# A GRU with logits on one core: the candidate products ahead of the reset products, with one signal, and the update gate signalled by a logits unit

## The chip, the cores and the metric

One core of one Trainium2 chip runs the whole program. The metric is the device time of one execution in microseconds (us), lower is better. Before the change it is 1211.37 us, the median of 3 runs (1210.36 to 1212.18).

## The reference, cut to what matters

2048 sequences of 50 tokens go through a GRU of width 128 (three gates: z update, r reset, and the candidate, called c in the kernel). The state after the last valid token is multiplied with the whole embedding table, 12501 rows of 128, which gives 2048 x 12501 logits in float32.

```python
x = emb_table[input_ids]
xp = jnp.einsum('bth,hk->btk', x, kernel) + b_i
def step(h, xt):
    rec = h @ rec_kernel + b_r
    xz, xr, xh = jnp.split(xt, 3, axis=-1)
    rz, rr, rh = jnp.split(rec, 3, axis=-1)
    z = jax.nn.sigmoid(xz + rz)
    r = jax.nn.sigmoid(xr + rr)
    hh = jnp.tanh(xh + r * rh)
    h_new = z * h + (1.0 - z) * hh
    return (h_new, h_new)
logits = last @ emb_table.T
```

## The kernel before, in words

Two things are made once. First the input products of every token of the vocabulary (x times the input kernel, 384 numbers per token) are computed and stored in HBM as `gate_table`. After that the input side of a step is a gather: one indirect DMA of GpSimd (POOL) fetches the 384 numbers of 128 sequences. A wide block needs four of them, a half block two, 800 in all.

The 2048 sequences are four lanes of 512. A **block** is one time step of a lane (512 wide), or of half a lane (256 wide). The 250 blocks stand in a fixed order, written in `schedule`:

- **Stage 1**, blocks 0 to 99: lanes 0 and 1 by turns, all wide, 400 gathers. No logits yet. The state product of a gate is one float32 matmul (two passes in the trace). In every fourth block a chunk of the embedding table is also transposed for later use.
- **Stage 2**, blocks 100 to 199: a wide block of lane 2, then a half block of lane 3, by turns, 300 gathers. One wide and one half block are called a **pair** below; there are 50. The state product of a gate is three float32r matmuls here: the state is split into a high and a low part (`state_hi`, `state_lo`), and the gate's product is high x high, high x low, low x high. PE also works at logits here.
- **Stage 3**, blocks 200 to 249: half blocks of lane 3, 100 gathers, with logits.
- **Tail**: the logits that are left, with no more steps.

A logits **unit** is three matmuls of 512 columns into one of the two banks of `x_ps`; it signals `s_unit`, and ScalarE (ACT) copies it out (in the tail VectorE, DVE, takes every second). In stage 2 a wide block has one unit in `front` of its candidate's transposes and one `behind` them; a half block has two in front and none behind.

Each engine runs its own list in order, and the lists meet only at semaphores. For one block:

- PE (`step`): transposes of the gathered r rows into `r_ps` (L440); r and c state products (L448, or L453, L454 and L457), each with a signal `s_rec`; the z rows and z state product, with a signal `s_z_in`; the front units; then a wait for `s_scaled`, and the transposes of the gathered c rows on top of what DVE left in `c_ps` (L440), with the signal `s_turned`; then the unit behind.
- ACT (`gate`): sigmoid of r (L590), sigmoid of z (L592), tanh of the candidate (L599). In half blocks the front units' copies (L582) stand between z and tanh (`early`), in wide blocks the two copies stand behind the tanh.
- DVE (`update`): r times the candidate's state product (L723, it signals `s_scaled`; called the scaling below), then the high and low part of the *previous* block's state (L705, L707), then z times the old state (L728), (z-1) times tanh (L732), and the new state (L735).
- POOL (L390): for each gather a wait that paces it and frees its buffer: for a block's four gathers the transposes of an old block, then two signals of `s_rec`, then one of `s_z_in`.

Of the kernel before, what the change touches and what calls it, by code (L numbers as in the profile page):

```python
# [26 lines left out]
class Block:  # L27
# [12 lines left out]
    front: range = range(0)  # L40
    behind: range = range(0)
    early: bool = False


@dataclass
# [23 lines left out]
def plan(T, chunks):  # L69

    order, split_from, units, groups = schedule(T)
    RING = 8
    taken = [0] * (2 * LANES)
    latest = [-1] * (2 * LANES)
    filled, user = [0] * RING, [-1] * RING
    blocks, place = [], 0
    for g, (lane, c0, width) in enumerate(order):
        halves = range(2 * lane + c0 // HALF, 2 * lane + (c0 + width) // HALF)
        t = taken[halves[0]]
        assert all(taken[h] == t for h in halves)  # L80
        slots = [(place + i) % RING for i in range(len(halves))]
        place += len(halves)
        freed = max(user[s] for s in slots)
        for s in slots:
            filled[s] += 1
            user[s] = g
        blocks.append(Block(lane, c0, width, t, max(latest[h] for h in halves), slots, [filled[s] for s in slots], freed))
        blocks[g].split = g >= split_from and t > 0
        for h in halves:
            taken[h] += 1  # L90
            latest[h] = g
    assert all(n == T for n in taken)


    follower, parts = [None] * (2 * LANES), 0
    wanted = [False] * len(blocks)
    for g in reversed(range(len(blocks))):
        b = blocks[g]
        for h in range(2 * b.lane + b.c0 // HALF, 2 * b.lane + (b.c0 + b.width) // HALF):
            if follower[h] is None or blocks[follower[h]].split:  # L100
                wanted[g] = True
            follower[h] = g
    for g, b in enumerate(blocks):
        if wanted[g]:
            parts += 1
            b.parts = parts
    for i in range(len(chunks)):
        blocks[4 * i].vocab = i


    unit = 0
    for g, b in enumerate(blocks):
        front, behind, b.early = units(g)
        b.front, b.behind = range(unit, unit + front), range(unit + front, unit + front + behind)
        unit += front + behind
    assert unit % 2 == 0
    pairs = []
    for group in groups:
        for i, (v0, width) in enumerate(chunks):
            for h in group:  # L120
                parts = blocks[latest[h]].parts if i == 0 else 0
                for b in blocks:
                    if 2 * len(pairs) in (*b.front, *b.behind):
                        assert blocks.index(b) > max(latest[h], 4 * len(chunks) - 4)
                pairs.append(Pair(2 * h, v0, width, parts))
    assert len(pairs) == 2 * LANES * len(chunks)
    return blocks, pairs, unit // 2


def gru_logits(nc, ids, mask, emb, w_in, w_rec, bias, out):  # L130

    B, T = ids.shape
# [24 lines left out]
    with ExitStack() as ctx:  # L157
# [82 lines left out]
        s_rec = sem("s_rec")  # L240
# [118 lines left out]
        @block.gpsimd  # L359
        def _(pool):  # L360
            nc.gpsimd.memset(ident[:].bitcast(F32), 0.0).then_inc(s_zeroed, 1)
            nc.gpsimd.iota(t_int, pattern=[[1, T]], base=0, channel_multiplier=0).then_inc(s_iota, 1)
            nc.gpsimd.iota(copy_int[:], pattern=[[0, 1]], base=1, channel_multiplier=1).then_inc(s_iota, 1)
            pool.wait_ge(s_zeroed, 1)
            nc.gpsimd.affine_select(out=ident[:], in_=ident[:].bitcast(F32), compare_op=ALU.not_equal, fill=1.0, base=0,
                                    pattern=[[-1, P]], channel_multiplier=1).then_inc(s_ident, 1)
            if VP > V:
                nc.gpsimd.memset(embT_hi[:, V:VP].bitcast(F32), 0.0)
                nc.gpsimd.memset(embT_lo[:, V:VP].bitcast(F32), 0.0)
            for lane in range(2):  # L370
                nc.gpsimd.memset(state[:, lane], 0.0).then_inc(s_start, 1)

            for k in range(STORES):
                pool.wait_ge(s_table[k], 16 * stores_of(k, len(CHUNKS)))
            pool.wait_ge(s_freeze_out, 16)
            pool.wait_ge(s_copies, 16)

            pool.wait_ge(s_math, MATH_STEPS)
            for b in blocks:
                for i, slot, n, tile in tiles_of(b):  # L380
                    if b.freed >= 0:
                        if i == 0:
                            pool.wait_ge(s_turned, b.freed + 1)
                        elif i == 1:
                            pool.wait_ge(s_rec, 2 * b.freed + 3)
                        elif i == 2:
                            pool.wait_ge(s_rec, 2 * b.freed + 4)
                        else:
                            pool.wait_ge(s_z_in, b.freed + 2)
                    nc.gpsimd.indirect_dma_start(  # L390
                        tile_rows(slot, n).bitcast(F32), None, table,
                        bass.IndirectOffsetOnAxis(ap=index[:, tile, b.t:b.t + 1], axis=0)).then_inc(s_gather[slot], 16)

        @block.tensor
        def _(pe):
# [50 lines left out]
            def add_state(bank, h, gate, first):  # L446

                return nc.tensor.matmul(bank, w_rec_sb[:, gate * H:(gate + 1) * H], h, start=first, stop=True,  # L448
                                        skip_group_check=True)
# [6 lines left out]
            def add_low(bank, low, gate):  # L456
                return nc.tensor.matmul(bank, w_rec_hi[:, gate * H:(gate + 1) * H], low, start=False, stop=True,  # L457
                                        skip_group_check=True)
# [31 lines left out]
            def step(g, b):  # L490


                h, high, low = (s[:, b.lane, b.c0:b.c0 + b.width] for s in (state, state_hi, state_lo))
                z_bank, r_bank, c_bank = (t[:, g % SETS, 0:b.width] for t in (z_ps, r_ps, c_ps))
                for slot, use in zip(b.slots, b.uses):
                    pe.wait_ge(s_gather[slot], 16 * 2 * use)
                pe.wait_ge(s_z, g + 1)
                add_rows(r_bank, b, 1, True)
                if b.t == 0:
                    pe.wait_ge(s_start, 2 if b.lane < 2 else 4)  # L500
                if g >= SETS:
                    pe.wait_ge(s_state, max(b.prev, g - SETS) + 1)
                if not b.split:
                    add_state(r_bank, h, 1, False).then_inc(s_rec, 1)
                    add_state(c_bank, h, 2, True).then_inc(s_rec, 1)
                    add_rows(z_bank, b, 0, True)
                    add_state(z_bank, h, 0, False).then_inc(s_z_in, 1)
                else:
                    pe.wait_ge(s_state_hi, blocks[b.prev].parts)
                    add_high(r_bank, high, 1, False)  # L510
                    add_high(c_bank, high, 2, True)
                    pe.wait_ge(s_state_lo, blocks[b.prev].parts)
                    add_low(r_bank, low, 1).then_inc(s_rec, 1)
                    add_low(c_bank, low, 2).then_inc(s_rec, 1)
                    add_rows(z_bank, b, 0, True)
                    add_high(z_bank, high, 0, False)
                    add_low(z_bank, low, 0).then_inc(s_z_in, 1)
                if b.vocab >= 0:
                    vocabulary(b.vocab)
                for w in b.front:  # L520
                    unit_beside(w)
                pe.wait_ge(s_scaled, g + 1)
                add_rows(c_bank, b, 2, False).then_inc(s_turned, 1)
                for w in b.behind:
                    unit_beside(w)
# [16 lines left out]
        def _(act):  # L542
# [42 lines left out]
            def gate(g, b):  # L585

                r, new = r_sb[:, g % SETS, 0:b.width], cand[:, g % SETS, 0:b.width]
                r_bank, z_bank, c_bank = (t[:, g % SETS, 0:b.width] for t in (r_ps, z_ps, c_ps))
                act.wait_ge(s_rec, 2 * g + 1)
                nc.scalar.activation(r, r_bank, ACT.Sigmoid, bias=zr_bias[:, 1:2]).then_inc(s_r, 1)  # L590
                act.wait_ge(s_z_in, g + 1)
                nc.scalar.activation(z_bank, z_bank, ACT.Sigmoid, bias=zr_bias[:, 0:1]).then_inc(s_z, 1)  # L592
                if b.vocab >= 0:
                    high_part(b.vocab)
# [15 lines left out]
        def _(dve):  # L610
# [105 lines left out]
            def update(g, b):  # L716
# [1 line left out]

                h = state[:, b.lane, b.c0:b.c0 + b.width]
                z, r, new, kept_b, c_bank = (t[:, g % SETS, 0:b.width] for t in (z_ps, r_sb, cand, kept, c_ps))  # L720
                dve.wait_ge(s_rec, 2 * g + 2)
                dve.wait_ge(s_r, g + 1)
                nc.vector.scalar_tensor_tensor(out=c_bank, in0=c_bank, scalar=bias_sb[:, 1, 2:3], in1=r,  # L723
                                               op0=ALU.add, op1=ALU.mult).then_inc(s_scaled, 1)
# [53 lines left out]
```

## Time and profile before

| | |
|---|---|
| time, median of 3 runs | 1211.37 us |
| the profiled execution's own time | 1210.24 us |
| its span, first to last instruction | 1208.4 us |
| mean granted clock of TensorE in it | 0.990 |
| PE busy | 1065.7 us (88%) |
| DVE busy | 798.4 us (66%) |
| POOL busy | 764.8 us (63%) |
| ACT busy | 694.0 us (57%) |

The profile is of one execution. Times are us from the span's start. Matmuls are pipelined: one starts while the one ahead is still shown, so the distance between starts tells what a matmul costs PE, and the shown duration tells when its result is there. The same holds for ACT and DVE to a smaller degree. PEld are the weight loads that go ahead of matmuls.

### The profile page before, as it was taken

How to read it: one execution, taken by the hardware profiler on the slowest of the kernel's cores; microseconds unless marked ns; L12 is line 12 of the kernel's file. 1: busy time of each engine (PE TensorE's matmuls, PEld its weight loads, DVE VectorE, ACT ScalarE, POOL GpSimd, SP SyncE). 2: the span in 40 equal slices, each digit the busy share in tenths (PEclk: the TensorE clock that was granted, in tenths of full speed). 3: DMA queues.
4: the chain of work that ended last, by engine and by line, in shares of the span. 5: the costliest groups of instructions: out<-in, count | busy, mean ns of one | idle time of the engine just before them, and what ended most of it. 6: DMA issues, size and time to landing. Idle time of an engine off the chain costs nothing.

```text
span 1208.4 us, 17546 instructions
## 1 busy us (share of the span) xinstructions
PE 1065.7 (88%) x6031; PEld 803.3 (66%) x6031; DVE 798.4 (66%) x1481; ACT 694.0 (57%) x1203; POOL 764.8 (63%) x812
## 2 busy tenths in 40 slices
PE   6868777787777778777899999999999999999997
PEld 6864444444444444444588888888888888888765
DVE  5745555555555555565678788788888887777544
ACT  3543444444444444444477777777777788888543
POOL 0017777777777777777777777777777777663000
PEclk8988999999999999999999999999999999999999
DMA  8986565656565666565689899999999999997798
GB/s 241 355 325 175 166 175 167 175 166 174 167 175 167 175 167 175 166 175 167 170 255 295 286 292 295 298 295 294 293 298 294 294 298 327 312 307 267 257 343 320
DMA packets 127495, 294.29 MB, mean 244 GB/s; under 512 B 18096, under 2 KB 33456, under 8 KB 127408
## 3 DMA queue, kind: packets, MB, share of 16 engines
q0 software_dynamic: 51200, 157.34, 46.0%
q1 hardware_dynamic: 76208, 135.84, 31.2%
q8 instruction: 49, 0.80, 0.3%
q14 instruction: 38, 0.31, 0.1%
HBM read 171.30 MB, written 121.81 MB: 243 GB/s over the span
## 4 chain that ended last, share of the span: by engine, by line
PE 47%; POOL 33%; issue 11%; DMA 6%; DVE 2%; ACT 0%; SPq 0%; DVEq 0%
POOL gathered L390 33%; PE x_ps L473 6%; PE x_ps L474 6%; PE x_ps L475 6%; DMA out_dram<-logits 4%; PE z_ps L453 3%; PE r_ps L453 3%; PE r_ps L440 3%; PE c_ps L440 2%; PE z_ps L440 2%; PE c_ps L457 2%; PE r_ps L454 2%; PE r_ps L457 2%; PE z_ps L454 2%; PE c_ps L453 2%
## 5 line engine op out<-in xcount | busy, mean ns | idle before, releaser
L390 POOL DMA_INDIRECT gathered<-gate_table,index x800 | 762.9, 954 | 339.3 <-issue 231.1
L590 ACT ACTIVATE table_rows<-r_ps,zr_bias 128x512 f32<-128x512 f32 (+1 forms) x250 | 151.2, 605 | 200.4 <-PE r_ps L448 163.3
L723 DVE SCALAR_TENSOR_TENSOR c_ps<-c_ps,bias_sb,table_rows 128x512 f32<-128x512 f32 (+1 forms) x250 | 162.7, 651 | 132.9 <-PE c_ps L448 99.8
L592 ACT ACTIVATE z_ps<-z_ps,zr_bias 128x512 f32<-128x512 f32 (+1 forms) x250 | 144.2, 577 | 183.6 <-PE z_ps L448 143.7
L582 ACT ACTIVATE logits<-x_ps,nan_row 128x512 f32<-128x512 f32 (+1 forms) x325 | 214.4, 678 | 44.2 <-PE x_ps L475 27.3
L728 DVE TENSOR_TENSOR table_rows<-z_ps,state 128x512 f32<-128x512 f32 (+1 forms) x250 | 144.9, 580 | 113.4 <-ACT z_ps L592 113.2
L440 PE MATMUL r_ps<-ident,gathered 128*128 128x128 f32 x800 | 107.8, 248 | 119.4 <-issue 106.6
L732 DVE SCALAR_TENSOR_TENSOR c_ps<-z_ps,table_rows 128x512 f32<-128x512 f32 (+1 forms) x250 | 147.7, 591 | 60.1 <-ACT table_rows L599 59.5
L440 PEld LDWEIGHTS r_ps<-ident,gathered 128*128 128x128 f32 x800 | 84.9, 141 | 138.5 <-issue 129.8
L735 DVE TENSOR_TENSOR state<-table_rows,c_ps 128x512 f32<-128x512 f32 (+1 forms) x250 | 145.3, 581 | 26.1
L599 ACT ACTIVATE table_rows<-c_ps,bias_sb 128x512 f32<-128x512 f32 (+1 forms) x250 | 149.7, 599 | 16.2 <-PE c_ps L440 14.8
L473 PE MATMUL x_ps<-embT_hi,state_hi 128*128 128x512 f32 (+1 forms) x350 | 141.9, 405 | 0.8 <-ACT logits L582 0.6
L440 PE MATMUL z_ps<-ident,gathered 128*128 128x128 f32 x800 | 138.6, 286 | 0.0
L474 PE MATMUL x_ps<-embT_lo,state_hi 128*128 128x512 f32 (+1 forms) x350 | 136.6, 390 | 0.0
L475 PE MATMUL x_ps<-embT_hi,state_lo 128*128 128x512 f32 (+1 forms) x350 | 136.0, 389 | 0.0
L440 PEld LDWEIGHTS c_ps<-ident,gathered 128*128 128x128 f32 x800 | 94.5, 141 | 61.8 <-DVE c_ps L723 36.9
L440 PEld LDWEIGHTS z_ps<-ident,gathered 128*128 128x128 f32 x800 | 92.6, 141 | 61.0 <-issue 54.2
L440 PE MATMUL c_ps<-ident,gathered 128*128 128x128 f32 x800 | 114.4, 256 | 0.4 <-DVE c_ps L723 0.3
L448 PE MATMUL r_ps<-state,w_rec_sb 128*128 128x512 f32 (+1 forms) x206 | 113.5, 633 | 0.0
L448 PE MATMUL z_ps<-state,w_rec_sb 128*128 128x512 f32 (+1 forms) x206 | 112.2, 627 | 0.0
L448 PE MATMUL c_ps<-state,w_rec_sb 128*128 128x512 f32 (+1 forms) x206 | 105.7, 595 | 0.0
L707 DVE TENSOR_TENSOR state_lo<-state,state_hi 128x256 fp32r<-128x256 f32 (+1 forms) x152 | 78.8, 518 | 5.2
(97 smaller groups left out, 1535.3 us busy)
## 6 DMA issues: line engine op xcount, KB each, us to landing
out_dram<-logits SPq DMA_DIRECT2D x192, 512.0 KB, 4.9
gate_table<-table_rows SPq DMA_DIRECT2D x24, 768.0 KB, 4.9
gathered<-gate_table,index POOLq DMA_INDIRECT x800
emb_rows<-in_L_rec_emb_table_dram SPq DMA_DIRECT2D x48, 256.0 KB, 5.3
out_dram<-logits SPq DMA_DIRECT2D x8, 213.0 KB, 3.7
logits<-in_r_input_ids_dram SPq DMA_DIRECT2D x1, 400.0 KB, 5.2
logits<-in_r_input_mask_dram SPq DMA_DIRECT2D x1, 400.0 KB, 6.7
gate_table<-table_rows SPq DMA_DIRECT2D x2, 192.0 KB, 9.4
```

The source lines that it names most:

```text
L390: nc.gpsimd.indirect_dma_start(tile_rows(slot, n).bitcast(F32), None, table, bass.IndirectOffsetOnAxis(ap=index[:, tile, b.t:b.t + 1], axi ...
L440: turned = nc.tensor.matmul(bank[:, n * P:(n + 1) * P].bitcast(F32R), tile_rows(slot, k)[:, gate * H:(gate + 1) * H], ident[:], is_transpo ...
L448: return nc.tensor.matmul(bank, w_rec_sb[:, gate * H:(gate + 1) * H], h, start=first, stop=True, skip_group_check=True)
L473: nc.tensor.matmul(bank[:, 0:even], high, embT_hi[:, bass.ds(pair.v0, even)], start=True, stop=False)
L474: nc.tensor.matmul(bank[:, 0:even], high, embT_lo[:, bass.ds(pair.v0, even)], start=False, stop=False)
L475: nc.tensor.matmul(bank[:, 0:even], low, embT_hi[:, bass.ds(pair.v0, even)], start=False, stop=True).then_inc(s_unit, 1)
L582: nc.scalar.activation(logits[:, p * UPP + j, 0:pair.width], bank[:, 0:pair.width], ACT.Identity, bias=nan_row[:, pair.tile + j:pair.tile ...
L590: nc.scalar.activation(r, r_bank, ACT.Sigmoid, bias=zr_bias[:, 1:2]).then_inc(s_r, 1)
L599: nc.scalar.activation(new, c_bank, ACT.Tanh, bias=bias_sb[:, 0, 2:3]).then_inc(s_cand, 1)
L723: nc.vector.scalar_tensor_tensor(out=c_bank, in0=c_bank, scalar=bias_sb[:, 1, 2:3], in1=r, op0=ALU.add, op1=ALU.mult).then_inc(s_scaled, 1)
L732: nc.vector.scalar_tensor_tensor(out=c_bank, in0=z, scalar=-1.0, in1=new, op0=ALU.add, op1=ALU.mult).then_inc(s_new, 1)
L735: nc.vector.tensor_tensor(h, kept_b, c_bank, ALU.subtract).then_inc(s_state, 1)
```

## The change: what it does

`joint` holds for all blocks of the first 700 gathers, which are the 200 blocks of stages 1 and 2. In them the candidate's state product stands in front of r's, and only the last matmul of r signals `s_rec`, once for both. ACT's r sigmoid and DVE's scaling wait for that one signal. `z_joint` holds for joint blocks with units in front, which are the 100 blocks of stage 2: there the z product signals nothing, and ACT's z sigmoid waits for `s_unit` of the block's last front unit. The waits of the gathers count the signals that are left: in joint blocks the second and third gather wait for the same kind of signal, and the fourth for the z signals of blocks that still have one. Stage 3 and the tail keep order and signals.

```diff
+        b.joint = not b.split or g < 2 * T + 4 * (T // 2)
+        b.rec = (blocks[g - 1].rec if g > 0 else 0) + (1 if b.joint else 2)
+        b.z_joint = b.joint and front > 0
+        b.alone = (blocks[g - 1].alone if g > 0 else 0) + (not b.z_joint)
...
-                        elif i == 1:
-                            pool.wait_ge(s_rec, 2 * b.freed + 3)
-                        elif i == 2:
-                            pool.wait_ge(s_rec, 2 * b.freed + 4)
+                        elif i < 3:
+                            pool.wait_ge(s_rec, blocks[b.freed + 1].rec if i == 2 else blocks[b.freed].rec + 1)
                         else:
-                            pool.wait_ge(s_z_in, b.freed + 2)
+                            pool.wait_ge(s_z_in, blocks[b.freed + 1].alone)
...
                 if not b.split:
+                    add_state(c_bank, h, 2, True)
                     add_state(r_bank, h, 1, False).then_inc(s_rec, 1)
-                    add_state(c_bank, h, 2, True).then_inc(s_rec, 1)
                     add_rows(z_bank, b, 0, True)
-                    add_state(z_bank, h, 0, False).then_inc(s_z_in, 1)
+                    z_done = add_state(z_bank, h, 0, False)
+                elif b.joint:
+                    pe.wait_ge(s_state_hi, blocks[b.prev].parts)
+                    add_high(c_bank, high, 2, True)
+                    add_high(r_bank, high, 1, False)
+                    pe.wait_ge(s_state_lo, blocks[b.prev].parts)
+                    add_low(c_bank, low, 2)
+                    add_low(r_bank, low, 1).then_inc(s_rec, 1)
+                    add_rows(z_bank, b, 0, True)
+                    add_high(z_bank, high, 0, False)
+                    z_done = add_low(z_bank, low, 0)
...
-                    add_low(z_bank, low, 0).then_inc(s_z_in, 1)
+                    z_done = add_low(z_bank, low, 0)
+                if not b.z_joint:
+                    z_done.then_inc(s_z_in, 1)
...
-                act.wait_ge(s_rec, 2 * g + 1)
+                act.wait_ge(s_rec, b.rec if b.joint else b.rec - 1)
                 nc.scalar.activation(r, r_bank, ACT.Sigmoid, bias=zr_bias[:, 1:2]).then_inc(s_r, 1)
-                act.wait_ge(s_z_in, g + 1)
+                if b.z_joint:
+                    act.wait_ge(s_unit, b.front[-1] + 1)
+                else:
+                    act.wait_ge(s_z_in, b.alone)
...
-                dve.wait_ge(s_rec, 2 * g + 2)
+                dve.wait_ge(s_rec, b.rec)
```

On PE, in a wide block of stage 2, these rows stood from the state products to the z product (the name behind `L...` is the bank written, then weights and moving operand):

```order
L453 MATMUL r_ps<-state_hi,w_rec_hi 128x512 [waits s_state_hi,s_state]
L454 MATMUL r_ps<-state_hi,w_rec_lo 128x512
L453 MATMUL c_ps<-state_hi,w_rec_hi 128x512
L454 MATMUL c_ps<-state_hi,w_rec_lo 128x512
L457 MATMUL r_ps<-state_lo,w_rec_hi 128x512 [waits s_state_lo]
L457 MATMUL c_ps<-state_lo,w_rec_hi 128x512
L440 MATMUL z_ps<-ident,gathered 128x128 x4
```

And these stand there in the changed kernel, where the lines have moved by six:

```order
L459 MATMUL c_ps<-state_hi,w_rec_hi 128x512 [waits s_state_hi,s_state]
L460 MATMUL c_ps<-state_hi,w_rec_lo 128x512
L459 MATMUL r_ps<-state_hi,w_rec_hi 128x512
L460 MATMUL r_ps<-state_hi,w_rec_lo 128x512
L463 MATMUL c_ps<-state_lo,w_rec_hi 128x512 [waits s_state_lo]
L463 MATMUL r_ps<-state_lo,w_rec_hi 128x512
L446 MATMUL z_ps<-ident,gathered 128x128 x4
```

The matmul that ends the r product is now the last of the six; it was the fifth.

On ACT, in the same stage, a half block and the wide block behind it had these rows:

```order
L590 ACTIVATE table_rows<-r_ps,zr_bias 128x256 [waits s_rec]
L592 ACTIVATE z_ps<-z_ps,zr_bias 128x256 [waits s_z_in]
L582 ACTIVATE logits<-x_ps,nan_row 128x512 [waits s_out3,s_unit] x2
L599 ACTIVATE table_rows<-c_ps,bias_sb 128x256 [waits s_turned]
L590 ACTIVATE table_rows<-r_ps,zr_bias 128x512 [waits s_rec]
L592 ACTIVATE z_ps<-z_ps,zr_bias 128x512 [waits s_z_in]
L599 ACTIVATE table_rows<-c_ps,bias_sb 128x512 [waits s_turned]
```

In the changed kernel they are in the same order:

```order
L608 ACTIVATE table_rows<-r_ps,zr_bias 128x256 [waits s_rec]
L613 ACTIVATE z_ps<-z_ps,zr_bias 128x256 [waits s_unit]
L600 ACTIVATE logits<-x_ps,nan_row 128x512 [waits s_out3,s_unit] x2
L620 ACTIVATE table_rows<-c_ps,bias_sb 128x256 [waits s_turned]
L608 ACTIVATE table_rows<-r_ps,zr_bias 128x512 [waits s_rec]
L613 ACTIVATE z_ps<-z_ps,zr_bias 128x512 [waits s_unit]
L620 ACTIVATE table_rows<-c_ps,bias_sb 128x512 [waits s_turned]
```

Nothing moved on ACT's list; the z sigmoid's wait is for another signal, and in a half block the copies of both front units and the tanh stand behind that wait.

## Rows read from the trace of the kernel before

**Rows 1.** Windows: stage 1 and stage 2; busy us per engine, clock, DMA share.

```profile
84.00:590.00 506.00, 394.93 (x1891) 227.78 (x1891) 287.18 (x423) 206.24 (x323) 382.26 (x404) 0.98 0.60 170
622.00:975.00 353.00, 351.00 (x2216) 298.77 (x2216) 282.24 (x553) 264.98 (x461) 267.88 (x280) 1.00 0.91 293
```

**Rows 2.** Timeline of POOL: second, 17th and 401st gather; start, us, idle ahead.

```profile
86.32 0.95 POOL L390 DMA_INDIRECT gathered<-gate_table,index  x1 [0.30 <-issue]
...
105.12 0.95 POOL L390 DMA_INDIRECT gathered<-gate_table,index  x1 [0.30 <-issue]
...
585.91 0.94 POOL L390 DMA_INDIRECT gathered<-gate_table,index  x1 [0.30 <-issue]
```

**Rows 3.** Timeline of one block in stage 1, and the start of the next.

```profile
403.73 1.02 PE L448 MATMUL c_ps<-state,w_rec_sb 128*128 128x512 f32 x2
...
404.80 0.76 DVE L723 SCALAR_TENSOR_TENSOR c_ps<-c_ps,bias_sb,table_rows 128x512 f32<-128x512 f32 x1 [0.94 <-PE c_ps L448]
...
405.61 0.67 PE L440 MATMUL c_ps<-ident,gathered 128*128 128x128 f32 x4
...
407.55 0.51 PE L440 MATMUL r_ps<-ident,gathered 128*128 128x128 f32 x4 [1.27 <-issue]
```

**Rows 4.** Timeline of stage 2: wide block, half block, next wide block's scaling.

```profile
702.93 0.40 PE L454 MATMUL c_ps<-state_hi,w_rec_lo 128*128 128x512 f32 x1
...
703.17 0.40 PE L457 MATMUL r_ps<-state_lo,w_rec_hi 128*128 128x512 f32 x1
...
703.40 0.39 PE L457 MATMUL c_ps<-state_lo,w_rec_hi 128*128 128x512 f32 x1
...
704.41 0.76 DVE L723 SCALAR_TENSOR_TENSOR c_ps<-c_ps,bias_sb,table_rows 128x512 f32<-128x512 f32 x1 [0.47 <-ACT table_rows L590]
...
705.15 0.40 PE L475 MATMUL x_ps<-embT_hi,state_lo 128*128 128x512 f32 x1
705.22 0.48 PEld L440 LDWEIGHTS c_ps<-ident,gathered 128*128 128x128 f32 x4
...
705.88 0.69 ACT L599 ACTIVATE table_rows<-c_ps,bias_sb 128x512 f32<-128x512 f32 x1 [0.33 <-PE c_ps L440]
...
706.47 1.26 ACT L582 ACTIVATE logits<-x_ps,nan_row 128x512 f32<-128x512 f32 x2
...
707.61 0.49 ACT L590 ACTIVATE table_rows<-r_ps,zr_bias 128x256 f32<-128x256 f32 x1
...
708.11 0.45 ACT L592 ACTIVATE z_ps<-z_ps,zr_bias 128x256 f32<-128x256 f32 x1
...
709.07 0.39 PE L475 MATMUL x_ps<-embT_hi,state_lo 128*128 128x512 f32 x1
...
710.09 0.47 ACT L599 ACTIVATE table_rows<-c_ps,bias_sb 128x256 f32<-128x256 f32 x1
...
710.58 0.43 DVE L732 SCALAR_TENSOR_TENSOR c_ps<-z_ps,table_rows 128x256 f32<-128x256 f32 x1 [0.49 <-ACT table_rows L599]
...
711.12 0.42 DVE L735 TENSOR_TENSOR state<-table_rows,c_ps 128x256 f32<-128x256 f32 x1
...
712.01 0.76 DVE L723 SCALAR_TENSOR_TENSOR c_ps<-c_ps,bias_sb,table_rows 128x512 f32<-128x512 f32 x1 [0.47 <-ACT table_rows L590]
```

**Rows 5.** Timeline of stage 3: 256-wide instructions back to back on ACT.

```profile
1051.59 0.47 ACT L599 ACTIVATE table_rows<-c_ps,bias_sb 128x256 f32<-128x256 f32 x1
1051.94 0.48 ACT L590 ACTIVATE table_rows<-r_ps,zr_bias 128x256 f32<-128x256 f32 x1
```

**Rows 6.** Timeline of stage 3: the same on DVE.

```profile
1052.62 0.42 DVE L735 TENSOR_TENSOR state<-table_rows,c_ps 128x256 f32<-128x256 f32 x1
1052.96 0.49 DVE L723 SCALAR_TENSOR_TENSOR c_ps<-c_ps,bias_sb,table_rows 128x256 f32<-128x256 f32 x1
```

**Rows 7.** Timeline: the r sigmoid of the first and the 50th wide block, stage 2.

```profile
594.29 0.69 ACT L590 ACTIVATE table_rows<-r_ps,zr_bias 128x512 f32<-128x512 f32 x1 [1.73 <-PE r_ps L448]
...
970.69 0.69 ACT L590 ACTIVATE table_rows<-r_ps,zr_bias 128x512 f32<-128x512 f32 x1 [0.65 <-PE r_ps L457]
```

More of the change, by code:

```diff
@@ L42 @@
     early: bool = False
+    joint: bool = False
+    rec: int = 0
+    z_joint: bool = False
+    alone: int = 0
 @dataclass
```

## The prediction

> **What bounds the kernel now.** I read the windows by stage first, then POOL's timeline, then one block of stage 1 and one pair of stage 2, engine by engine. The windows show two stages with different limits: in stage 1 PE is busy 394.93 of 506 us, in stage 2 351.00 of 353 us, at a granted clock of 0.98 and 1.00 [rows 1].
>
> Stage 1 is set by POOL. Its second gather starts at 86.32, its 17th at 105.12 (1.253 us each, and up to there no gather waits for a block), and its 401st at 585.91, (585.91 - 86.32) / 399 = 1.252 us each [rows 2]. The pace with waits is that without: POOL never stood still for a buffer, and four gathers, 5.01 us, are the price of a wide block. PE has room in it. Its candidate transposes are over at 405.61 + 0.67 = 406.28, and then it is idle for 1.27 us until the next block's rows are there [rows 3].
>
> Stage 2 is set by PE. From one wide block's scaling (704.41) to the next (712.01) a pair takes 7.60 us [rows 4]; its six gathers need 6 x 1.252 = 7.51 us, a little less. But PE's lead over what it waits for is thin at one place. The front unit's last matmul starts at 705.15, DVE's scaling ends at 704.41 + 0.76 = 705.17, and the weights for the candidate's transposes are loaded at 705.22, 0.05 us behind the scaling [rows 4]. So in the wide block any delay of the scaling beyond some 0.06 us (705.22 - 705.15) stops PE, or beyond 0.17 us if the load's lead on its own matmul can be used up as well (a matmul of 512 columns takes PE 0.23 us, so that one starts at 705.15 + 0.23 = 705.38 at the earliest).
>
> **The change part by part.** *Fewer signals.* 200 `s_rec` and 100 `s_z_in` signals go. What does a signal cost PE? The matmul with r's signal starts at 703.17 and the next at 703.40, 0.23 us on; the one ahead of it, without a signal, started at 702.93, 0.24 us ahead [rows 4]. I take nothing; the rows could hide 0.01 us each, 2 us for the 200 that go in stage 2.
>
> The Trainium skill (TensorE: Matmul & The Clock Gate, "The cost: per-tile semaphore tail") puts some 26 ns on each increment, as increments serialize. By that figure the 200 signals of stage 2 would be an estimated gain of 5 us; the trace shows no step of that size between the two distances.
>
> *Stage 1, c ahead of r.* r's signal comes one state product later, at most 1.02 us (the c row) [rows 3]. The scaling, now at 404.80, and the c transposes, now right behind it at 405.61, move by as much, so the transposes end at 406.28 + 1.02 = 407.30 at the latest, 0.25 us ahead of the next block's rows at 407.55. What is queued behind is that block, and it waits for its gather anyway; the lane's own next step is two blocks, 10 us, away. Cost 0, hidden by POOL's pace. Without that cover it would be 100 x 1.0 us.
>
> *Stage 2, c ahead of r.* In a wide block r's signal moves by one matmul, 0.23 us, and so does the scaling, 704.41 to 704.64, and its end, 705.40. Alone that stops PE for 0.23 - 0.17 = 0.06 to 0.23 us per wide block [rows 4]. In a half block ACT is busy with copies until 707.61, so r's signal, half as much later, hides.
>
> *Stage 2, z behind the front units.* In a half block z's sigmoid is at 708.11 now; then it waits for the second unit, whose last matmul ends at 709.07 + 0.39 = 709.46 [rows 4]. Queued behind it on ACT are both copies and the tanh, and the tanh's block waits for all of them. Worked through with starts:
> - An ACT instruction follows a 256-wide one after 0.35 us (1051.59 to 1051.94) [rows 5], and a 512-wide one after 0.57 to 0.59 us (706.47 to 707.61 for two, 705.88 to 706.47) [rows 4].
> - The tanh at 710.09 now stands 0.59 behind the second copy, which thus started at 709.50, 0.04 behind the unit's end. In the new order z takes that place: z 709.50, first copy 709.85, second 710.42, tanh 711.01. That is 0.92 us later.
> - DVE goes on 0.02 us behind the tanh's end (710.09 + 0.47 to 710.58): (z-1) times tanh at 711.01 + 0.47 + 0.02 = 711.50, the new state 0.54 later (710.58 to 711.12) at 712.04 [rows 4].
> - The next wide block's scaling stands behind the new state on DVE, and follows a 256-wide one after 0.34 us (1052.62 to 1052.96) [rows 6]: 712.38. It is at 712.01 now, and r's own delay would give 712.24. So the scaling is 0.37 us late, and the later of the two counts, not their sum.
>
> The stop of PE is then 0.37 less a slack of 0 to 0.17, that is 0.20 to 0.37 us; I take 0.37 - 0.06 = 0.31, near the upper end: the load follows the scaling by 0.05 us today, so the 0.06 us that it now stands behind the unit's last matmul are the slack that the rows show. It does not grow from pair to pair: the units, and so z, the copies and the tanh, move with PE. With 49 pairs that have a half block ahead: 49 x 0.31 = 15.2 us.
>
> In a wide block z waits for one unit, until 705.15 + 0.40 + 0.04 = 705.59, and the tanh, now at 705.88, starts at 705.59 + 0.59 = 706.18. The half block's r sigmoid moves from 707.61 to 707.91; PE itself is 0.31 late by then, so nothing new waits. Cost 0; without that cover 49 x 0.3 = 15 us more.
>
> *What is given back.* 49 pairs of stage 2 take 970.69 - 594.29 = 376.4 us, 4.0 more than 49 x 7.60 [rows 7]: some pairs wait for a gather to land. A later PE waits less for them. I take back 2.5 us, between 0 and 4.
>
> *Gathers.* The second gather of a block now waits as long as the third, the fourth of a wide block hardly at all. POOL has 7.51 us of work in pairs of over 7.60: 0. Bounded above by 0.1 us in 50 pairs, 5 us, if it became the pace. *Into stage 3.* The last half block's state is 0.9 us late and its followers keep their order: 0.5 us once, between 0 and 0.9.
>
> **Sum.** 15.2 - 2.5 + 0.5 = 13.2 us on the profiled execution's 1210.24 us: 1223. That execution lies 1.1 us below the median of 1211.37 and within the runs shown.
>
> **The rivals.**
> - *Only r's delay counts.* If ACT and DVE start a step earlier than the distances above, z's wait goes into their idle time and 0.06 to 0.23 us per wide block stay: 3 to 11 us less 2.5, about 1215. For it: 0.13 us in the chain z, copies, tanh is all that parts the two. Against: each distance is one between instructions that already stand back to back.
> - *Nothing to be seen.* The slack of 0.17 is there in full and late gathers hide the rest: 1210 to 1213.
> - *Faster.* Each signal did hold PE, and the moved waits find idle time on ACT: 2 us by the rows' bound, 1208. It decides if the scaling of a wide block stays within 0.06 us of its place; against it speaks that the r product alone moves by 0.23. The skill's page named above would put this case at an estimated 1205.
> - *Larger.* The half block's own scaling becomes late too, since ACT has its wide tanh 0.30 us later: some 0.3 us more per pair, 1239. Against it: PE is late by as much.
>
> **How the numbers follow.** 0.2% of 1211, 2.4 us, is about what a measurement of this kernel can tell from no change. Forecast (1217 to 1233): 0.55. Only r's delay: 0.20, of which 0.03 within 0.2%. Larger: 0.07. Nothing: 0.10. Faster: 0.08. So slower 0.55 + 0.17 + 0.07 = 0.79, same 0.13, faster 0.08. The range goes from 1212, which takes in r's delay alone, to 1233, the upper price of each step (49 x 0.37 = 18, no time given back, 0.9 at the end, and 4 for a clumsier restart of PE).
>
> **What would show it.** Right: in stage 1 the r sigmoid some 0.9 us later within the block and the block still at 5.01 us; in stage 2 pairs of about 7.9 us, a wait of PE's c transposes for the scaling in each wide block, the half block's tanh about 1.5 us behind its last unit's end instead of 0.63, and the next wide block's scaling right behind the new state on DVE. Stage 3 as before, at a later hour. Wrong: pairs still of 7.60 us (the slack sufficed), stage 1 blocks of more than 5.01 us (POOL's cover gone), or a pair well over 8.1 us.

## The result, and the profile after

The changed kernel takes 1222.05 us (median of 7 runs, 1220.31 to 1224.57) against 1210.24 us before (median of 8, 1208.23 to 1212.18). The ratio is 1.0101, 95% interval 1.0088 to 1.0114: slower by 1.0%, some 12 us. The profiled execution took 1221.04 us with a span of 1219.2 us, 10.8 us more than the span before, at a mean granted clock of 0.992 (0.990 before).

The windows of the changed kernel for stage 1 and stage 2 (the columns as in [rows 1]; stage 2 ends later now, so its window is longer):

```profile
84.00:590.00 506.00, 415.90 (x1894) 223.32 (x1894) 294.14 (x423) 212.37 (x323) 382.20 (x404) 0.99 0.60 170
622.00:986.50 364.50, 360.98 (x2213) 295.83 (x2212) 282.47 (x555) 249.81 (x460) 272.90 (x283) 1.00 0.90 286
```

Stage 1 keeps its pace (the gathers below), and stage 2 is the part that grew. PE's shown busy time is a poor guide to both. In stage 1 it rose by 21 us with practically the same number of matmuls (1894, 1891 before). In stage 2 PE is still shown as busy nearly all the time: a busy share does not show stops of a third of a microsecond per pair, since the last matmul ahead of each is still drawn while PE waits. The distances between starts do show them.

POOL's timeline in the changed kernel answers to [rows 2], second and 401st gather:

```profile
86.31 0.95 POOL L396 DMA_INDIRECT gathered<-gate_table,index  x1 [0.30 <-issue]
...
585.17 0.95 POOL L396 DMA_INDIRECT gathered<-gate_table,index  x1 [0.30 <-issue]
```

That is 1.250 us a gather, 0.002 less than before; the experiments show below that this is not the change's doing. One block of stage 1 in the changed kernel answers to [rows 3]:

```profile
305.22 0.76 DVE L744 SCALAR_TENSOR_TENSOR c_ps<-c_ps,bias_sb,table_rows 128x512 f32<-128x512 f32 x1 [1.36 <-ACT table_rows L608]
...
306.03 0.40 PEld L446 LDWEIGHTS c_ps<-ident,gathered 128*128 128x128 f32 x4 [1.26 <-DVE c_ps L744]
306.03 0.54 PE L446 MATMUL c_ps<-ident,gathered 128*128 128x128 f32 x4 [0.43 <-DVE c_ps L744]
...
306.97 0.51 PE L446 MATMUL r_ps<-ident,gathered 128*128 128x128 f32 x4 [0.40 <-issue]
```

PE now waits 0.43 us for the scaling, and has 0.40 us left (1.27 before) ahead of the next block's rows. The wait moved from one side of the transposes to the other, and POOL's pace covers both.

The pair of stage 2 answers to [rows 4]. This is the changed kernel's timeline, from one wide block's scaling over the half block to the next:

```profile
792.32 0.75 DVE L744 SCALAR_TENSOR_TENSOR c_ps<-c_ps,bias_sb,table_rows 128x512 f32<-128x512 f32 x1
...
792.67 0.40 PE L481 MATMUL x_ps<-embT_hi,state_lo 128*128 128x512 f32 x1
...
793.10 0.66 ACT L613 ACTIVATE z_ps<-z_ps,zr_bias 128x512 f32<-128x512 f32 x1 [1.06 <-PE x_ps L481]
793.12 0.39 PEld L446 LDWEIGHTS c_ps<-ident,gathered 128*128 128x128 f32 x4 [0.50 <-DVE c_ps L744]
793.12 0.54 PE L446 MATMUL c_ps<-ident,gathered 128*128 128x128 f32 x4
...
793.50 0.47 PE L479 MATMUL x_ps<-embT_hi,state_hi 128*128 128x512 f32 x1
...
796.88 0.39 PE L481 MATMUL x_ps<-embT_hi,state_lo 128*128 128x512 f32 x1
...
797.30 0.45 ACT L613 ACTIVATE z_ps<-z_ps,zr_bias 128x256 f32<-128x256 f32 x1 [1.40 <-PE x_ps L481]
797.68 1.26 ACT L600 ACTIVATE logits<-x_ps,nan_row 128x512 f32<-128x512 f32 x2
...
798.82 0.48 ACT L620 ACTIVATE table_rows<-c_ps,bias_sb 128x256 f32<-128x256 f32 x1
...
799.23 0.69 ACT L608 ACTIVATE table_rows<-r_ps,zr_bias 128x512 f32<-128x512 f32 x1
799.33 0.43 DVE L753 SCALAR_TENSOR_TENSOR c_ps<-z_ps,table_rows 128x256 f32<-128x256 f32 x1 [1.12 <-ACT table_rows L620]
...
799.87 0.42 DVE L756 TENSOR_TENSOR state<-table_rows,c_ps 128x256 f32<-128x256 f32 x1
...
800.21 0.75 DVE L744 SCALAR_TENSOR_TENSOR c_ps<-c_ps,bias_sb,table_rows 128x512 f32<-128x512 f32 x1
```

A pair takes 800.21 - 792.32 = 7.89 us (7.60 before). Count everything from the start of the half block's last unit matmul, 796.88 here and 709.07 before. The tanh came 1.02 us behind it and now comes 1.94 behind, 0.92 later. The next wide block's scaling came 2.94 behind and now comes 3.33, 0.39 later; it follows the new state by 0.34 with no wait between, while the r sigmoid had been over since 799.92. PE's load for the candidate's transposes waits 0.50 us for it, and follows its end (792.32 + 0.75) by 0.05.

The r sigmoid of the first and the 50th wide block of stage 2 in the changed kernel answers to [rows 7]:

```profile
594.34 0.69 ACT L608 ACTIVATE table_rows<-r_ps,zr_bias 128x512 f32<-128x512 f32 x1 [2.09 <-PE r_ps L454]
...
980.83 0.69 ACT L608 ACTIVATE table_rows<-r_ps,zr_bias 128x512 f32<-128x512 f32 x1
```

So the 10.8 us of the two profiled spans lie thus: up to the first wide block's r sigmoid, 0.05; the 49 pairs, 386.49 - 376.40 = 10.1; from the 50th wide block to the last r sigmoid, 1.0 (154.50 against 153.49); behind that, -0.3.

These marks hide something. The first block of a lane in stage 2 still has its state products in plain float32, as in stage 1, so in the first wide block r's signal moved by a whole such product. PE's r transposes, which open a block, are the steadier mark. Those of the first and the 50th wide block, two rows from before and two from the changed kernel:

```profile
592.82 0.51 PE L440 MATMUL r_ps<-ident,gathered 128*128 128x128 f32 x4 [1.27 <-issue]
...
968.92 0.50 PE L440 MATMUL r_ps<-ident,gathered 128*128 128x128 f32 x4
```

```profile
592.00 0.51 PE L446 MATMUL r_ps<-ident,gathered 128*128 128x128 f32 x4 [0.48 <-issue]
...
978.82 0.51 PE L446 MATMUL r_ps<-ident,gathered 128*128 128x128 f32 x4
```

The r sigmoid of the first wide block came 1.47 us behind them and now comes 2.34. By these rows the 49 pairs took 376.10 us and take 386.82, 10.7 more.

### The profile page after: what moved, and what is told of

Read it like the earlier page. It is cut to its first block, busy times and chain, and to the rows that moved or that the text cites. A ratio compares the mean times of both kernels' runs of the same rounds, so it can differ in the third digit from the quotient of the medians.

```text
span 1219.2 us, 17546 instructions
## 1 busy us (share of the span) xinstructions
PE 1097.2 (90%) x6031; PEld 796.2 (65%) x6031; DVE 805.0 (66%) x1481; ACT 684.5 (56%) x1203; POOL 764.8 (63%) x812
## 4 chain that ended last, share of the span: by engine, by line
PE 56%; DVE 10%; ACT 10%; issue 10%; POOL 8%; DMA 5%; SPq 0%; DVEq 0%; ACTq 0%
POOL gathered L396 8%; DVE c_ps L744 7%; PE c_ps L446 6%; PE c_ps L454 6%; PE x_ps L479 5%; PE r_ps L454 5%; PE x_ps L481 5%; PE x_ps L480 5%; ACT logits L600 5%; PE r_ps L446 4%; ACT table_rows L608 3%; DMA out_dram<-logits 3%; DVE c_ps L753 2%; PE z_ps L459 2%; PE z_ps L446 1%
## 5 line engine op out<-in xcount | busy, mean ns | idle before, releaser
L600 ACT ACTIVATE logits<-x_ps,nan_row 128x512 f32<-128x512 f32 (+1 forms) x325 | 208.5, 677 | 30.5 <-PE x_ps L481 16.3
L446 PEld LDWEIGHTS c_ps<-ident,gathered 128*128 128x128 f32 x800 | 87.1, 140 | 140.8 <-DVE c_ps L744 127.6
L446 PE MATMUL c_ps<-ident,gathered 128*128 128x128 f32 x800 | 109.5, 250 | 38.5 <-DVE c_ps L744 35.3
L454 PE MATMUL c_ps<-state,w_rec_sb 128*128 128x512 f32 (+1 forms) x206 | 112.6, 628 | 0.0
L454 PE MATMUL r_ps<-state,w_rec_sb 128*128 128x512 f32 (+1 forms) x206 | 104.6, 589 | 0.0
```

Of the source, the lines that this page charges most:

```text
L446: turned = nc.tensor.matmul(bank[:, n * P:(n + 1) * P].bitcast(F32R), tile_rows(slot, k)[:, gate * H:(gate + 1) * H], ident[:], is_transpo ...
L600: nc.scalar.activation(logits[:, p * UPP + j, 0:pair.width], bank[:, 0:pair.width], ACT.Identity, bias=nan_row[:, pair.tile + j:pair.tile ...
```

## The experiments

**Theory.** The loss is made in stage 2. In a half block z now waits for the second front unit on ACT, and two copies and the tanh are queued behind it; the new state and, behind it on DVE, the next wide block's scaling are late, and PE stops there. **Rivals.** The loss is r's later signal. Stage 1 pays. A signal costs PE something, so that the signals taken away gave part of it back.

All times are against the kernel before on the same chip in the same runs. The ratio is estimated from all runs and can differ from that of the two medians given below by up to 0.1%. "Pair" is the median of the 49 distances of wide r sigmoids in the one profiled execution of each kernel; "49 pairs" is their sum. The five sums with pairs of 7.60 or 7.61 us, before among them, lie between 375.5 and 377.4, so a difference of 1 to 2 us between two sums says nothing.

| kernel | ratio to before (95% interval) | pair, us | 49 pairs, us |
|---|---|---|---|
| before | 1 | 7.60 | 376.4 |
| the change | 1.0101 (1.0088 to 1.0114) | 7.90 | 386.5 |
| stage 1 only | 1.0000 (0.9990 to 1.0009) | 7.61 | 377.4 |
| z only, stage 2 | 1.0119 (1.0102 to 1.0135) | 7.89 | 387.9 |
| z only, half blocks | 1.0117 (1.0102 to 1.0131) | 7.90 | 387.2 |
| z only, wide blocks | 1.0009 (1.0000 to 1.0018) | 7.60 | 376.4 |
| c first only, stage 2 | 1.0038 (1.0024 to 1.0052) | 7.74 | 381.3 |
| the change, z behind the first unit | 1.0056 (1.0042 to 1.0069) | 7.74 | 381.3 |
| the change, a copy ahead of z | 1.0046 (1.0034 to 1.0059) | 7.73 | 382.0 |
| before, 1682 signals more | 1.0000 (0.9991 to 1.0009) | 7.60 | 376.7 |
| before, tanh ahead of a copy | 0.9994 (0.9985 to 1.0002) | 7.60 | 375.5 |

**Stage 1 only.** Against the change:

```diff
-        b.joint = not b.split or g < 2 * T + 4 * (T // 2)
+        b.joint = g < 2 * T
...
-        b.z_joint = b.joint and front > 0
+        b.z_joint = False
```

Here and in the experiments below, blocks with plain float32 products that are not `joint` also get back the old order, r ahead of c, with both signals (lines left out).

> Only stage 1 (blocks 0 to 99) has c ahead of r with one signal; stages 2 and 3 are as before the change. Theory (POOL's pace covers it, the loss is all in stage 2): within 2 us of the kernel before, blocks still 5.00 us apart, the r sigmoid 0.84 us later behind its gathers. Rival (stage 1 pays for its later r signal): part of the 12 us is here, several us slower than before. Rival (fewer signals and waits help POOL or PE): 1 to 3 us faster.

Measured: 1207.0 us against 1206.17, no difference. POOL's pace in its trace is 1.253 us a gather, and in the other kernels 1.250 to 1.253 whichever order and signals they have, so the 0.002 us between before and after is a difference from run to run. The r sigmoid comes 2.33 us behind the start of its block's r transposes (median of stage 1; 1.47 before), and nothing shows for it in the time. Stage 1 neither pays nor gains.

**z only, stage 2.** The order and both signals of r and c as before; z as in the change:

```diff
-        b.joint = not b.split or g < 2 * T + 4 * (T // 2)
+        b.joint = False
...
-        b.z_joint = b.joint and front > 0
+        b.z_joint = 2 * T <= g < 4 * T
```

> Order and signals of r and c as before the change everywhere; only z's signal goes in stage 2, and its sigmoid waits for the block's last front unit. Theory (the half block's z, two copies, tanh, new state, and the next wide block's scaling behind them): the scaling is as late as with the whole change, pairs of 7.88 to 7.90 us, 9 to 12 us slower than before. Rival (r's later signal is what counts): pairs of 7.60 us, no difference.

Measured: 1219.68 us against 1206.17, and pairs of 7.89 us. The wait of z alone makes the whole change's pair. Its 13.5 us are more than the 9 to 12 expected. Its 49 pairs are 11.5 us longer than before, and 1.0 more lies between the 50th wide block and the last r sigmoid (154.54 against 153.49); the last 1 us has no place in the trace, and the profiled execution (1218.19) was the fastest of the four.

**z only, half blocks.** As the one above, with

```diff
-        b.z_joint = 2 * T <= g < 4 * T
+        b.z_joint = 2 * T <= g < 4 * T and b.width == HALF
```

> Order and signals of r and c as before; only the half blocks of stage 2 let z's sigmoid wait for their second front unit. Theory: all of the loss is here, pairs of 7.88 to 7.90 us, 9 to 12 us slower than before. Rival (it takes wide and half blocks together): clearly less than the whole change.

Measured: 1218.20 us against 1204.79, pairs of 7.90. The 13.4 us are again above the 9 to 12 expected, and as much as z costs in both kinds of block. So the loss is in the half blocks. That z alone costs some 1.6 us more than the whole change (11.8) is not explained; the intervals of the two ratios overlap. The timeline of DVE and of PE's load in this kernel shows the same place as in the change:

```profile
789.86 0.43 DVE L757 SCALAR_TENSOR_TENSOR c_ps<-z_ps,table_rows 128x256 f32<-128x256 f32 x1 [1.12 <-ACT table_rows L624]
790.40 0.42 DVE L760 TENSOR_TENSOR state<-table_rows,c_ps 128x256 f32<-128x256 f32 x1
790.74 0.75 DVE L748 SCALAR_TENSOR_TENSOR c_ps<-c_ps,bias_sb,table_rows 128x512 f32<-128x512 f32 x1
...
791.54 0.39 PEld L446 LDWEIGHTS c_ps<-ident,gathered 128*128 128x128 f32 x4 [0.51 <-DVE c_ps L748]
```

The scaling (790.74) stands 0.34 behind the new state (790.40), as after a 256-wide instruction in [rows 6]: DVE's own queue is what it waits for.

**z only, wide blocks.** The same with `b.width == LANE`.

> Order and signals of r and c as before; only the wide blocks of stage 2 let z's sigmoid wait for their one front unit, half blocks keep z's own signal. Theory: the wide tanh is 0.3 us late, nobody waits for it, pairs of 7.60 us and no difference beyond 1 us. Rival (the wide block's later z and tanh push the half block's r sigmoid and copies, and that counts): 3 us or more slower.

Measured: 1204.96 us against 1204.79; the ratio's interval begins at 1.0000, and the pairs are 7.60. In its trace z of a wide block waits 1.30 us for the unit, and the load of the transposes follows the scaling as before. The last rows are the half block behind it:

```profile
701.40 0.76 DVE L748 SCALAR_TENSOR_TENSOR c_ps<-c_ps,bias_sb,table_rows 128x512 f32<-128x512 f32 x1 [0.46 <-ACT table_rows L612]
702.15 0.40 PE L481 MATMUL x_ps<-embT_hi,state_lo 128*128 128x512 f32 x1
702.22 0.48 PEld L446 LDWEIGHTS c_ps<-ident,gathered 128*128 128x128 f32 x4
702.58 0.66 ACT L617 ACTIVATE z_ps<-z_ps,zr_bias 128x512 f32<-128x512 f32 x1 [1.30 <-PE x_ps L481]
...
703.17 0.68 ACT L624 ACTIVATE table_rows<-c_ps,bias_sb 128x512 f32<-128x512 f32 x1
...
706.05 0.39 PE L481 MATMUL x_ps<-embT_hi,state_lo 128*128 128x512 f32 x1
...
707.07 0.47 ACT L624 ACTIVATE table_rows<-c_ps,bias_sb 128x256 f32<-128x256 f32 x1
```

The same edit costs 13 us in one kind of block and some 2 at most in the other. In a wide block z waits for one unit, and no copies stand between z and the tanh: the wide tanh is 1.02 us behind the start of the unit's last matmul (702.15 to 703.17), 0.73 before (705.15 to 705.88 in [rows 4]), so 0.29 later. And nothing of that reaches the next scaling: the half block's tanh is 1.02 us behind its own last unit matmul, as before.

**c first only, stage 2.** z keeps its signal:

```diff
-        b.joint = not b.split or g < 2 * T + 4 * (T // 2)
+        b.joint = 2 * T <= g < 4 * T
...
-        b.z_joint = b.joint and front > 0
+        b.z_joint = False
```

> In stage 2 alone c stands ahead of r with one signal; z keeps its own signal; stages 1 and 3 as before. Theory: r's signal alone makes the wide block's scaling 0.23 us late, of which 0.06 to 0.17 us are slack: pairs of 7.66 to 7.77 us, 0 to 6 us slower, since later pairs also wait less for gathers. Rival (r's later signal is what counts): all of it, pairs of 7.9 us, 10 to 12 us slower.

Measured: 1210.72 us against 1206.17 and pairs of 7.74. In its timeline the scaling waits for the r sigmoid, not for DVE's queue, and PE's load waits for the scaling:

```profile
788.02 0.69 ACT L612 ACTIVATE table_rows<-r_ps,zr_bias 128x512 f32<-128x512 f32 x1 [0.88 <-PE r_ps L463]
788.83 0.76 DVE L748 SCALAR_TENSOR_TENSOR c_ps<-c_ps,bias_sb,table_rows 128x512 f32<-128x512 f32 x1 [0.70 <-ACT table_rows L612]
...
789.64 0.39 PEld L446 LDWEIGHTS c_ps<-ident,gathered 128*128 128x128 f32 x4 [0.33 <-DVE c_ps L748]
```

Of the 0.23 us by which r is later, 0.14 reach PE, so the slack there is 0.09 us. And this edit's 4.6 us and the 13.4 of z in half blocks, made apart, are more than the 12 of both together: the scaling waits for the later of two, and does not pay twice.

**The change, z behind the first unit.** A smaller dose of the same wait:

```diff
-                    act.wait_ge(s_unit, b.front[-1] + 1)
+                    act.wait_ge(s_unit, b.front[0] + 1)
```

> The whole change, but z's sigmoid waits for the first front unit of its block in place of the last (only half blocks have two). Theory: the half block's tanh is then 0.2 us late in place of 0.92, which is less than r's own delay: the same time as c ahead of r in stage 2 alone, within 2 us, pairs of 7.66 to 7.77 us. Rival (any wait of z for a unit costs the same): pairs of 7.9 us, 10 to 12 us slower than before.

Measured: 1212.92 us against 1206.17, and 381.28 us for 49 pairs, where c first alone has 381.30. What is left is r's delay. Its median is 2.2 us above that of c first alone, a little over the 2 expected, with intervals that overlap.

**The change, a copy ahead of z.** In half blocks with the z wait:

```diff
+                ahead = b.front[:1] if b.z_joint and b.early else b.front[:0]
+                for w in ahead:
+                    copy_unit(w // UPP, w % UPP, x_ps[:, w % UPP])
                 if b.z_joint:
                     act.wait_ge(s_unit, b.front[-1] + 1)
...
                 if b.early:
-                    for w in b.front:
+                    for w in b.front[len(ahead):]:
```

> The whole change, but in the half blocks of stage 2 ACT's copy of the first front unit stands ahead of z's sigmoid instead of behind it; z still waits for the second unit. Theory (the loss is what is queued behind the waiting z on ACT: one copy of 0.57 us less there): the half block's tanh is 0.35 us late in place of 0.92, the wide block's scaling then waits for r alone, pairs of about 7.74 us, 4 to 7 us slower than before. Rival (the loss is z's own wait, as the old state's product on DVE needs z): pairs of 7.9 us, 12 us slower.

Measured: 1211.33 us against 1205.75, pairs of 7.73. z starts 0.44 us behind the start of the second unit's last matmul, 0.42 in the change, and the pairs are back at those of r alone; rows of its timeline (the unit's last matmul, z, tanh, r sigmoid of the next wide block, scaling):

```profile
785.68 0.40 PE L481 MATMUL x_ps<-embT_hi,state_lo 128*128 128x512 f32 x1
...
786.12 0.45 ACT L616 ACTIVATE z_ps<-z_ps,zr_bias 128x256 f32<-128x256 f32 x1
...
787.06 0.47 ACT L623 ACTIVATE table_rows<-c_ps,bias_sb 128x256 f32<-128x256 f32 x1
788.05 0.69 ACT L608 ACTIVATE table_rows<-r_ps,zr_bias 128x512 f32<-128x512 f32 x1 [0.52 <-PE r_ps L463]
...
788.84 0.76 DVE L747 SCALAR_TENSOR_TENSOR c_ps<-c_ps,bias_sb,table_rows 128x512 f32<-128x512 f32 x1 [0.32 <-ACT table_rows L608]
```

The tanh is 0.94 behind z's start in place of 1.52, and 1.38 behind the matmul (1.94 in the change, 1.02 before), and the scaling waits for the r sigmoid again. So it is not that z waits; it is what stands behind it.

**Before, 1682 signals more.** On the kernel before, to a semaphore that nobody waits for:

```diff
-                nc.tensor.matmul(bank, w_rec_hi[:, cols], high, start=first, stop=True, skip_group_check=True)
+                nc.tensor.matmul(bank, w_rec_hi[:, cols], high, start=first, stop=True,
+                                 skip_group_check=True).then_inc(s_more, 1)
...
-                nc.tensor.matmul(bank[:, 0:even], high, embT_hi[:, bass.ds(pair.v0, even)], start=True, stop=False)
+                nc.tensor.matmul(bank[:, 0:even], high, embT_hi[:, bass.ds(pair.v0, even)], start=True,
+                                 stop=False).then_inc(s_more, 1)
```

(and the same on the second matmul of each.)

> The kernel before with 1682 more signals on PE's matmuls, to a semaphore that nobody waits for: on the high-part products of r, c and z (6 per block of the split state, 147 blocks) and on the first two matmuls of all 400 units. Theory (a signal costs PE nothing, so taking 200 away in stage 2 gave nothing back): within 2 us of before, pairs of 7.60 us, matmuls of 512 columns still 0.23 us apart. Rival (signals cost PE some 26 ns each): some 40 us slower.

Measured: 1204.26 us against 1204.79. Three matmuls of one unit in its timeline, each now with a signal:

```profile
702.62 0.39 PE L476 MATMUL x_ps<-embT_hi,state_hi 128*128 128x512 f32 x1
702.85 0.40 PE L478 MATMUL x_ps<-embT_lo,state_hi 128*128 128x512 f32 x1
703.08 0.40 PE L480 MATMUL x_ps<-embT_hi,state_lo 128*128 128x512 f32 x1
```

They start 0.23 us apart, as the unsignalled ones do. The interval's lower and upper end, 1.1 us each way over 1682 signals, bound a signal to less than 1 ns of PE's time in this stream; in stage 2, where each pair carries 20 more of them, it stays at 7.60 us. Taking 300 away could give nothing back.

**Before, tanh ahead of a copy.** The one that looked for a faster kernel:

```diff
                 if b.early:
-                    for w in b.front:
+                    for w in b.front[:1]:
...
-                for w in (*(() if b.early else b.front), *b.behind):
+                for w in (*(b.front[1:] if b.early else b.front), *b.behind):
```

> The kernel before with one move on ACT: in half blocks of stages 2 and 3 the tanh stands ahead of the second front unit's copy instead of behind it. Theory (the chain tanh, new state, next scaling and state parts sets stage 3 by a little: 3.01 us a block, where PE's own matmuls make 2.96): stage 3 blocks of 2.96 us, 50 x 0.05 = 2.5 us faster; stage 2 stays at pairs of 7.60 us, as PE sets it. Rival (the copy was not in the way, or the next r sigmoid now waits for it): no difference or slower.

Measured: 1204.87 us against 1205.75, no difference that the interval can tell, and stage 3 stays at 3.01 us a block. ACT's timeline shows that the move itself was made, the tanh between the copies:

```profile
1054.08 0.69 ACT L582 ACTIVATE logits<-x_ps,nan_row 128x512 f32<-128x512 f32 x1 [0.25 <-PE x_ps L475]
1054.90 0.47 ACT L599 ACTIVATE table_rows<-c_ps,bias_sb 128x256 f32<-128x256 f32 x1
1055.28 0.68 ACT L582 ACTIVATE logits<-x_ps,nan_row 128x512 f32<-128x512 f32 x1
```

The tanh is 0.82 us behind the first copy's start (1.28 before), and the state after it as much earlier. That theory fell: stage 3 does not wait for this chain. What the 0.05 us a block are, between 3.01 and the 2.96 that I had worked out from stage 2's half blocks, stays open. No kernel here beats the one before the change.

## Why the prediction was right, point by point

The forecast was 1223 us with a range of 1212 to 1233, the measured median is 1222.05. In difference: 13.2 us on the profiled execution forecast, 10.8 measured between the two profiled executions, 11.8 between the medians. The mechanism held; two small terms were mis-sized, and they partly made up for each other, which is luck.

- **Stage 1 costs nothing, hidden by POOL's pace.** Shown by its own experiment (ratio 1.0000). PE's idle time ahead of the next block fell from 1.27 to 0.40 us, above the floor of 0.25 that the text gave; the r sigmoid is 0.86 us later, forecast some 0.9.
- **z in half blocks is the loss, r's delay comes second and does not add.** Shown: z alone makes pairs of 7.89 to 7.90 us, r alone 7.74, both together 7.90.
- **The chain z, copy, copy, tanh, state, scaling.** The tanh was forecast 0.92 us later and is 0.92 later. The scaling was forecast 0.37 later and is 0.39 later.
- **The slack of PE at the transposes.** Taken as 0.06 us out of 0 to 0.17; r's delay alone, 0.23 late and 0.14 lost, gives 0.09, and the whole change, 0.39 late and 0.30 lost, gives the same. So a pair lost 0.30 us, forecast 0.31: the lateness was set 0.02 too low and the slack 0.03 too low, and that the two cancel is luck. (By the prediction's own rows its slack is 0.07 and its upper end 0.16, from 705.15, 705.22 and 705.38, where it has 0.06 and 0.17.)
- **z in wide blocks costs nothing.** The pairs of that kernel are 7.60; its ratio, 1.0009, leaves room for up to 2 us. The wide tanh was forecast 0.30 later and is 0.29 later.
- **What is given back** was mis-sized: 2.5 us, bounds 0 to 4. The 49 pairs were 4.0 us above 49 x 7.60 before and are 0.6 below 49 x 7.90 now, so 4.6 came back by the r sigmoids. Counted from the r transposes (376.10 and 386.82) it was 3.7 above and is 0.3 below, 4.0. So more came back than the forecast took, about as much as the upper bound; whether the bound was passed cannot be told from two profiles. The bound had only the late gathers in it. Early pairs also lost less than 0.30: the second and third took 7.52 and 7.74 us from r transposes to r transposes.
- **Into stage 3** was mis-sized as well: 0.5 us, bounds 0 to 0.9; measured 1.0.
- **A signal costs PE nothing.** The text took 0 with a bound of 0.01 us each. Shown with 1682 signals more, at no cost. The 26 ns that the Trainium skill (TensorE: Matmul & The Clock Gate, "The cost: per-tile semaphore tail") fits for packed tiles would have been 44 us there, an estimate from that page; so for matmuls of 256 and 512 columns in a row the measurement decides, and the figure does not carry over to them.

## What to carry to other kernels

Before a wait is moved to a later event, list what is queued behind it on its engine and follow that list to the first instruction that PE waits for: here one moved wait cost 2 us at most in one kind of block and 13 us in another, where two copies and the tanh were queued behind it and PE's next stop behind these. Two delays that meet at one wait do not add; price each to the meeting point, and take the later. Taking signals away from PE in full stream gave nothing by itself here, and a merged signal is always the later of those that it replaces.

## What the runs showed of the hardware that was not expected

In the change PE's weight load for the candidate's transposes waits, and the first transpose is shown to start with it (793.12 both). The matmul behind the four transposes starts 0.38 us after the load (793.50), where it started 0.46 after it before (705.22 to 705.68 in the trace of before). That is 0.08 us less, close to the slack of 0.09 us found above; that this is where the slack comes from was not tested.

The pace of POOL's gathers, 400 of them without a stop, differs by 0.25% between executions (1.250 to 1.253 us each), and follows none of the edits: 1.2 us over stage 1, the size of the smallest differences that one would want to read from two single profiles.
